# A decoder layer: one score product behind the last block of U, the routed rows' transposes behind the q product, and the last P.V ahead of the count

## What was changed

On TensorE, the eighth score product (the last of the second half) stands behind the last block of U instead of ahead of it. The four transposes of the routed rows stand behind the W products (TR with q) instead of ahead of the transpose of U. In round 8 the P.V product stands ahead of the two count products. On VectorE, the `rows_of` of round 8 is left out there and stands in round 9, behind `layer_norm`.

```diff
--- before.py
+++ after.py
@@ -695,6 +695,11 @@
                     if k == KC - 1:
                         last.then_inc(S("sc_pe"), 1)
 
+            def counts(c, z):
+                pe.wait_ge(S("sel_done"), z + 1)
+                mm(bank(c, 2)[0:T, KC * T:KC * T + E], before[0:T, 0:T], r_eq[:], True, True)
+                mm(bank(c, 2)[0:T, KC * T + E:KC * T + 2 * E], ones[0:T, 0:T], r_eq[:], True, True).then_inc(S("cnt_pe"), 1)
+
             SC = [(hf, k) for hf in (0, 1) for k in range(KC)]
             for t in range(B + 2):
                 a, c, z = t, t - 1, t - 2
@@ -719,16 +724,11 @@
                 if solving:
                     earlier_blocks(a, *BLK[2])
                 if crossing:
-                    scores(c, SC[6:8])
+                    scores(c, SC[6:7])
                 if solving:
                     block_of_u(a, *BLK[2])
-                if routing:
-                    pe.wait_ge(S("xn_all"), z + 1)
-                    if crossing:
-                        pe.wait_ge(S("sc_dve"), c + 1)
-                    for k in range(KC):
-                        last = pe.transpose(bank(c, 0)[:, k * T:(k + 1) * T], XN[:, z, k * P:(k + 1) * P], ident[0:T, 0:T])
-                    last.then_inc(S("nt_pe"), 1)
+                if crossing:
+                    scores(c, SC[7:8])
                 if solving:
                     pe.wait_ge(S("u_ev"), NB * (a + 1))
                     transposed(UU[a % 2], a, 2, "ut_pe")
@@ -743,6 +743,13 @@
                 if t == 0:
                     query_norms()
                     pe.wait_ge(S("wo_in"), 16)
+                if routing:
+                    pe.wait_ge(S("xn_all"), z + 1)
+                    if crossing:
+                        pe.wait_ge(S("sc_dve"), c + 1)
+                    for k in range(KC):
+                        last = pe.transpose(bank(c, 0)[:, k * T:(k + 1) * T], XN[:, z, k * P:(k + 1) * P], ident[0:T, 0:T])
+                    last.then_inc(S("nt_pe"), 1)
                 if crossing:
                     pe.wait_ge(S("pr_done"), c + 1)
                     for j, s0, w in S2T:
@@ -768,15 +775,15 @@
                     last.then_inc(S("wo_pe"), 1)
                 if crossing:
                     pe.wait_ge(S("pt_ev"), c + 1)
-                if routing:
-                    pe.wait_ge(S("sel_done"), z + 1)
-                    mm(bank(c, 2)[0:T, KC * T:KC * T + E], before[0:T, 0:T], r_eq[:], True, True)
-                    mm(bank(c, 2)[0:T, KC * T + E:KC * T + 2 * E], ones[0:T, 0:T], r_eq[:], True, True).then_inc(S("cnt_pe"), 1)
+                if routing and t != B:
+                    counts(c, z)
                 if crossing:
                     pe.wait_ge(S(f"cn_in{c % 2}"), 32 * (c // 2 + 1))
                     for j, s0, w in S2T:
                         last = mm(bank(c, 1)[0:T, :], PT[0:w, j, :], CN[c % 2][0:w, j, :], j == 0, j == len(S2T) - 1)
                     last.then_inc(S("pv_pe"), 1)
+                if t == B:
+                    counts(c, z)
 
 
             def tile_transposed():
@@ -1205,6 +1212,8 @@
                     own(dve.reciprocal(rsum[:, z:z + 1], rsum[:, z:z + 1]))
                     own(stt(X[:, z, :], bank(z, 1)[0:T, :], rsum[:, z:z + 1], X[:, z, :], ALU.mult, ALU.add))
                     layer_norm(z, "mv_y")
+                    if t == B + 1:
+                        rows_of(z - 1)
                 if solving:
                     rest_of_v(a, *BLK[1])
                 if routing:
```

## What the kernel has to compute

```python
# recurrent attention, per step (q, k: convolved, silu, l2-normed; a, b: sigmoid gates)
Sk = einsum('bhde,bhe->bhd', S, kt)
S_new = at * S - at * bt * outer(Sk, kt) + bt * outer(vt, kt)
ot = einsum('bhd,bhde->bhe', qt, S_new)
...
# cross attention
logits = einsum('bqd,bkd->bqk', q, k) * D ** -0.5 + mask * NEG
y = einsum('bqk,bkd->bqd', softmax(logits), v)
...
# experts
probs = softmax(rmsnorm(x) @ router_weight.T); topk_w, topk_idx = top_k(probs, 2)
for e in range(8):
    gate, up = split(normed @ gate_up_weight[e].T)
    moe_out += combine[..., e, None] * ((silu(gate) * up) @ down_weight[e].T)
...
x = x + attn(layernorm(x)); x = x + xattn(layernorm(x), ctx, ctx, mask); x = x + ffn(layernorm(x))
```

## The kernel as it stood

| | |
|---|---|
| time, median of 3 runs | 976.77 us (976.74 to 977.55) |
| profiled execution | 972.64 us, span 971.0 us, mean granted clock 0.914 |
| TensorE, matmul (PE) | 851.8 us busy, 88% |
| TensorE, weight load (PEld) | 656.4 us, 68% |
| VectorE (DVE) | 545.3 us, 56% |
| ScalarE (ACT) | 344.6 us, 35% |
| GpSimd (POOL) | 283.3 us, 29% |
| chain that ended last | PE 63%, DVE 14%, DMA 9%, ACT 7%, issue 4% |

### One profiled run, no edit

The page is one execution under the profiler, slowest core; times in us unless marked ns, Lnnn a source line. Parts: engine busy times, 40 slices in busy tenths (PEclk is TensorE's granted clock), DMA queues, the critical chain, the costliest instruction groups (busy, mean ns, idle before and its releaser), DMA issues.

```text
span 971.0 us, 15192 instructions
## 1 busy us (share of the span) xinstructions
PE 851.8 (88%) x5664; PEld 656.4 (68%) x5664; DVE 545.3 (56%) x915; ACT 344.6 (35%) x560; POOL 283.3 (29%) x373
## 2 busy tenths in 40 slices
PE   5978689778998899987348899999999999999995
PEld 2554355465555555554147799989989899998984
DVE  5689759743465556645678842652565622246471
ACT  3341131712223322333447631531544411145351
POOL 0233629862212231221320321321322211132220
PEclk9998899957878987788669999999999999999998
DMA  6706879635335644434388961561473811128260
GB/s 201 261 20 132 149 132 386 178 139 160 109 110 169 195 117 139 146 97 147 99 276 288 327 213 33 177 234 33 137 266 117 279 43 33 33 83 281 95 203 14
DMA packets 83363, 151.71 MB, mean 156 GB/s; under 512 B 20526, under 2 KB 53294, under 8 KB 83306
## 3 DMA queue, kind: packets, MB, share of 16 engines
q1 hardware_dynamic: 75914, 135.83, 44.5%
q0 software_dynamic: 5936, 14.95, 4.8%
q10 hardware_dynamic: 1456, 0.18, 0.2%
HBM read 125.49 MB, written 28.33 MB: 158 GB/s over the span
## 4 chain that ended last, share of the span: by engine, by line
PE 63%; DVE 14%; DMA 9%; ACT 7%; issue 4%; ACTq 0%; POOL 0%; SPq 0%; DVEq 0%; POOLq 0%
PE PS L553 58%; DMA ST<-in_GU 6%; DVE GWL L1158 3%; DMA EB<-Ad 3%; ACT GWH L944 2%; DVE BB L1108 2%; PE PS L809 1%; DVE kT L1081 1%; PE PS L740 1%; ACT TR L935 1%; DVE EB L1074 1%; DVE EE L1236 1%; ACT MT L923 1%; DVE nmax L1229 1%; DMA ST<-in_DN 1%
## 5 line engine op out<-in xcount | busy, mean ns | idle before, releaser
L553 PE MATMUL PS<-GWH,XTH 128*128 128x384 f32 (+1 forms) x576 | 189.9, 330 | 12.6 <-DVE XTL L1153 10.3
L553 PE MATMUL PS<-GWH,XTL 128*128 128x384 f32 (+1 forms) x576 | 186.2, 323 | 0.0
L553 PE MATMUL PS<-GWL,XTH 128*128 128x384 f32 (+1 forms) x576 | 185.8, 322 | 0.0
L553 PEld LDWEIGHTS PS<-GWH,XTH 128*128 128x128 f32 x576 | 109.3, 190 | 16.3 <-issue 15.9
L1158 DVE TENSOR_TENSOR GWL<-ST,GWH 128x1536 fp32r<-128x1536 f32 (+1 forms) x64 | 102.1, 1622 | 17.4 <-ACT GWH L944 17.0
L553 PEld LDWEIGHTS PS<-GWL,XTH 128*128 128x128 f32 x576 | 109.3, 190 | 0.4
L553 PEld LDWEIGHTS PS<-GWH,XTL 128*128 128x128 f32 x576 | 109.0, 189 | 0.0
L1293 DVE TENSOR_TENSOR HH<-HH,PS 128x384 f32<-128x384 f32 x72 | 37.3, 518 | 126.8 <-ACT HH L1005 125.5
L1005 ACT ACTIVATE HH<-PS 128x384 f32<-128x384 f32 x72 | 33.2, 461 | 185.0 <-PE PS L553 180.6
L543 POOL DMA_INDIRECT out<-YS,g_idx x18 | 28.3, 1574 | 236.7 <-DVE YS L1304 236.7
L944 ACT ACTIVATE GWH<-ST 128x1536 fp32r<-128x1536 f32 (+1 forms) x64 | 86.8, 1379 | 29.8 <-DMA ST<-in_GU 29.5
(11 more groups left out here) (222 smaller groups left out, 1444.0 us busy)
## 6 DMA issues: line engine op xcount, KB each, us to landing
ST<-in_GU SPq DMA_DIRECT2D x48, 768.0 KB, 6.6
ST<-in_DN SPq DMA_DIRECT2D x24, 768.0 KB, 6.0
XGd<-ZR SPq DMA_DIRECT2D x38, 390.0 KB, 10.8
CT<-in_ctxT SPq DMA_DIRECT2D x8, 1444.0 KB, 7.7
CN<-in_ctx SPq DMA_DIRECT2D x8, 1280.0 KB
ST<-in_GU SPq DMA_DIRECT2D x16, 512.0 KB, 5.3
EB<-Ad SPq DMA_DIRECT2D x8, 625.0 KB
EE<-Ad SPq DMA_DIRECT2D x8, 625.0 KB
```

What stands on the lines that cost most here:

```text
L553: return pe.matmul(o, l, r, start=start, stop=stop)
```

## A guess before measuring

TensorE was taken to mostly set the pace in third-phase rounds, with stops for other engines. Gains of 1.8 us and 0.3 us in the rounds and 1.3 us in the tail sum to 3.4 us: 973.4 us, range 971.6 to 976.0.

## Timing with the edit

Faster: a run takes 1.2% less time than it did.

The changed kernel took 968.78 us (median of 20 runs, 955.45 to 975.97), the kernel before 977.07 us beside it (20 runs, 971.52 to 982.88). Over all 20 runs of each, the medians have a ratio of 0.9915 and the means of 0.9914 (8.4 us, standard error 1.3 us), so the change made the kernel faster by just under 1%. The recorded ratio, 0.9876 with a 95% interval of 0.9851 to 0.9902, flatters the change, because it leaves out the runs that lie over 1.5% above the fastest of their kernel: nine of the changed kernel, whose fastest took 955.45 us, and none of the kernel before.

The account below looks back on a forecast made before the run.

Parts of the forecast that it names:

- the tail: Rounds 8 and 9: P.V starts earlier and the row count is postponed, so `rstd` comes near 466.7 instead of 468.00, 1.3 us gained.
- U's chain: Third-phase rounds: U's last block, its transpose and the W products come about 0.6 us earlier; 1.8 us over three rounds.
- the three others: Rounds not waiting for `EE`: little expected, as the exponential still ends at the same time; 0.1 us each, 0.3 us together.
- Whether TensorE waits for `EE`: Product behind the decays: 3.3 us of waiting in three rounds, each of which should end 0.6 us earlier.
- The danger that the prediction named: P.V runs slower behind TensorE's stop, the count adds 1.3 us, rounds give nothing: 978.1 us; slower given 0.05.

## Afterwards

### Why the prediction was wrong

It forecast 973.4 us (971.6 to 976.0), 3.4 us less than the 976.77 us it started from; the kernel took 968.78 us, 8.3 us less than the kernel before beside it. The direction was right, the size was not. The main cause of the outcome is the new order inside the rounds: with it alone, and the tail as before, the kernel took 966.93 us (ratio 0.9873), with the tail alone 975.80 us (0.998). It works in two ways, a shorter chain in the round and a better clock of TensorE; by an estimate they are of about the same size.

**U's chain is shorter: right, but counted for too few rounds.** The third phase goes in rounds, and in each of them U's chain runs over TensorE, ScalarE and VectorE: the last block of U, its transpose, the W products (the transpose with q), and behind them VectorE's tile `EE`, which TensorE needs for the next product. The prediction gave 0.6 us to each of the three rounds in which the trace showed TensorE waiting for `EE`, and 0.1 us to the three others, 2.1 us together. The gain of 0.6 us is what a round shows: at the same granted clock of 0.89 a round took 31.2 to 31.35 us in the old order and 30.4 to 30.8 us in the new one, in four traces. The failed step is the number of rounds, 0.1 us for three of them. Whether TensorE waits for `EE` was the wrong sign to go by. In those three rounds TensorE had half clock (1.2 instead of 2.4 GHz) behind the W products and so reached the product that needs `EE` about when `EE` was there, or later: this product started 3.36 to 3.93 us behind the first W product, against 3.35 us in the rounds that waited. That belongs to one execution and not to the round. With dummies (products without use) that kept the clock up in the old order, TensorE waited 1.1 us for `EE` in every one of the rounds. Six rounds at 0.6 us would be 3.6 us.

**The clock was left out: by the estimate the largest miss.** The sum took the granted clock of the profiled execution as given, a term of nothing. The mean clock of the runs rose from 0.911 to 0.917, worth about 3.6 of the 8.0 us between the means (an estimate from the slope of time against clock within the kernels). That the stop ahead of U's transpose costs clock, and that work in it keeps the clock, is shown by two runs. With the routed transposes alone moved, TensorE was busy 0.73 of 2.00 us around U's transpose, then had half clock for 10 us in a round, and the kernel took 982.19 us. With three products without use in that stop, where the change has its score product, it was busy 1.41 of 2.00 us, kept the full clock, and took 968.45 us, although U's chain was no shorter. The Trainium skill tells of this in "TensorE: Matmul & The Clock Gate", section "A second HAM failure mode: psum-queue depth-cycling": short idle spells between groups of matmuls, often enough, make the clock go back and forth. The trace of the transposes alone agrees: single stops of 0.59 and 0.68 us, with 0.56 us of transposes between them, were followed by 10 us at half clock. Stops are not the whole of it. In the changed kernel's own trace the clock fell for 13.7 us in two of the six rounds, in the same place, with no stop of TensorE recorded in the 6.4 us ahead. So the score product's new place does not keep the half clock away in every round, and what brings it there stays open.

**Neither half of the order gains by itself.** The prediction treated the two moves in the rounds (the routed transposes and one score product) as one, and they are one. The transposes alone made the kernel 5.7 us slower by the medians (0.4% by the ratio, only just beyond the noise): nothing stood in the stop ahead of U's transpose, and the clock fell. The score product alone made it 14.5 us slower, because U's transpose then waited up to 1.7 us a round for a later maximum, and the clock fell too.

**The tail: right, and in part lucky.** Forecast were 1.3 us in the last two rounds, from an earlier P.V (the product that ends cross attention) and a postponed count. From the start of round 8's chain to `rstd`, a step of the norm behind P.V in round 9, the trace shows 34.0 us before and 32.7 us after, and VectorE's work on the low part of the experts' weights, not P.V, held the next step, as said (P.V done at 460.45, the low part at 460.86 us). The danger that the prediction named, a slower P.V behind TensorE's stop, depends on the clock: P.V took 6.78 us before and 6.99 us after (granted clock 0.79 and 0.77), but 8.41 us in the trace of the tail alone (0.64), where P.V ended last and the same stretch took 33.3 us. The run with the tail alone (0.998, interval 0.9948 to 1.0012) allows a gain of 1.3 us but does not show it by itself.

What stays open: how the gain divides between chain and clock, since the share of the clock is an estimate and may be off by 1 or 2 us or more; why the clock falls in some rounds and not in others; and why the kernel before, with dummies in its own stops, had as good a clock as the changed kernel (0.917) and still took 974.53 us. For the last the traces give a part: in the old order the wait for `EE` takes up part of what the half clock costs (its rounds took 31.3 to 31.9 us at a clock of 0.82 or 0.83, and 31.35 us at 0.89), so a better clock has little to give back there.

### What to carry to other kernels

Where TensorE waits several times in short succession, look at the granted clock of the stretch behind it: in one kernel here two stops of 0.6 and 0.7 us were followed by 10 us at half clock, and filling the first of them took 13.7 us off the kernel. Filling stops is no remedy by itself, though: where another engine's result ends the round, as in the kernel before, it gave a better clock and no time. A move that shortens a wait but puts two stops side by side can lose. One profiled execution shows one pattern of the clock: take the length of a round at equal clock from it, and the clock itself from many runs. And a wait can shrink because other work now fills it: look at when the next step starts, and not at the list of waits alone.

### What the runs showed of the hardware that was not expected

Three products without use (0.82 us of TensorE in a round) made a kernel 13.7 us faster, 982.19 to 968.45 us. The changed kernel's runs spread by 20 us (955.45 to 975.97) on one core, in step with their mean granted clock (0.931 to 0.908). And TensorE's clock fell to half for 13.7 us behind 6.4 us in which no stop was recorded (changed kernel, 296.30 us).
